# Merges, gathers, scalar order and first keys moved in a two-layer attention and feed-forward kernel

## The diff under test

- The 48 merges leave the router loop. They come after the slots are known, beside the scatters, together with two key tiles (KFRONT goes from 6 to 2); the other key tiles go through the expert loop.
- In attention zero ScalarE takes the exponential of unit m before the copy out of unit m-1 and the scaling of m; before, it took that of unit m+1 there.
- The gathers stand in decode 11 ahead of step 9; before, in decode 12 ahead of step 1.
- The keys of the first two heads are loaded at tile 12 of the query loop, their queries right behind it; before, both were loaded after the projection weights were split.
- ScalarE takes its part of that split at tile 10 of the query loop and VectorE its part at tile 12. A copy of the value scales (rvq) is read there, and the gathers' buffer has another place.

```diff
-KFRONT = 6
+KFRONT = 2
@@ sync
+                if t == 3 * NT // 4:
+                    sp.wait_ge(S["combined"], NT)
+                    for par in range(2):
+                        keys_in(par, par)
             for par in range(2):
                 sp.wait_ge(S[f"qt_saved{par}"], 16 * NT // 2)
+            queries_in(0, 0)
+            queries_in(1, 1)
             sp.wait_ge(S["wp_ready"], 2)
...
-            head_in(0, 0)
-            head_in(1, 1)
@@ gpsimd
-            between = {5: (6, sort_tokens), 12: (1, results_in)}
+            between = {5: (6, sort_tokens), 11: (9, results_in)}
@@ tensor
             for t in range(NT):
                 logits(t)
-                for n in range(3 * t, 3 * t + 3):
-                    merge0(n)
                 if t + 2 < NT:
                     token_turn(t + 2)
...
-            pe.wait_ge(S["merged"], E * WPARTS)
-            for t in range(KFRONT):
-                k_project(t)
-                if t:
-                    k_turn(t - 1)
+            k_project(0)
+            for n, (e, c) in enumerate(MERGES):
+                if n in (8, 12, 16, 20):
+                    k_project(1, parts=[n // 4 - 2])
+                if n == 28:
+                    k_turn(0)
+                rows = slice(2 * R * (e // 2), 2 * R * (e // 2) + 2 * R)
+                if n >= 4:
+                    pe.wait_ge(S["merged"], n - 3)
+                if n == 3:
+                    pe.wait_ge(S["slots_ready"], 1)
+                nc.tensor.matmul(bank((2, 3, 6, 0)[n % 4]), lA[rows, c * P:(c + 1) * P], lB[rows, e % 2, 0 if c < DC else 1],
+                                 start=True, stop=True).then_inc(S["merge_done"], 1)
@@ scalar
-            exp0(0)
             for m in range(4 * NT):
-                if m + 1 < 4 * NT:
-                    exp0(m + 1)
+                exp0(m)
                 if m:
                     turned0(m - 1)
                 scaled0(m)
...
+                if t == NT // 2 + 2:
+                    act.wait_ge(S["wp_scaled"], DC)
+                    nc.scalar.copy(wH1[:], wr[:]).then_inc(S["wp_hi"], 1)
+                    nc.scalar.copy(bpr[0:1, 0], bp[0:1]).then_inc(S["wp_hi"], 1)
             q_out(NT - 1)
-
-            act.wait_ge(S["wp_scaled"], DC)
-            nc.scalar.copy(wH1[:], wr[:]).then_inc(S["wp_hi"], 1)
-            nc.scalar.copy(bpr[0:1, 0], bp[0:1]).then_inc(S["wp_hi"], 1)
@@ vector
-            for t in range(KFRONT):
-                k_scale(t)
-                k_ints(t)
-                k_parts(t)
+            for n, (e, c) in enumerate(MERGES):
+                if n % (E * WPARTS // KFRONT) == 0:
+                    t = n // (E * WPARTS // KFRONT)
+                    k_scale(t)
+                    k_ints(t)
+                    k_parts(t)
+                dve.wait_ge(S["merge_done"], n + 1)
+                nc.vector.scalar_tensor_tensor(out=WM[:, e, c], in0=bank((2, 3, 6, 0)[n % 4]), scalar=2.0,
+                                               in1=WM[:, e, c], op0=ALU.mult, op1=ALU.add).then_inc(S["merged"], 1)
...
+                if t == 3 * NT // 4:
+                    dve.wait_ge(S["wp_hi"], 2)
+                    nc.vector.tensor_tensor(bpr[0:1, 1], bp[0:1], bpr[0:1, 0].bitcast(F32), ALU.subtract).then_inc(S["wp_ready"], 1)
+                    nc.vector.tensor_tensor(wL1[:], wr[:], wH1[:].bitcast(F32), ALU.subtract).then_inc(S["wp_ready"], 1)
             ended()
-            dve.wait_ge(S["wp_hi"], 2)
-            nc.vector.tensor_tensor(bpr[0:1, 1], bp[0:1], bpr[0:1, 0].bitcast(F32), ALU.subtract).then_inc(S["wp_ready"], 1)
-            nc.vector.tensor_tensor(wL1[:], wr[:], wH1[:].bitcast(F32), ALU.subtract).then_inc(S["wp_ready"], 1)
```

More of the change, by code:

```diff
@@ L170, in build @@
             with ExitStack() as s2:
+                yg = sb(s2, "yg", [P, YB, TOPK, D], F32)
                 bq = sb(s2, "bq", [P, D], F32)
@@ L179, in build @@
                 qts = sb(s2, "qts", [P, 2, D], BF16)
+                rvq = sb(s2, "rvq", [P, D], F32)
                 vii = sb(s2, "vii", [P, 2, D], I16)
@@ L183, in build @@
                 wL0 = sb(s2, "wL0", [P, DC, D], F32R)
-                yg = sb(s2, "yg", [P, YB, TOPK, D], F32)
                 bp = sb(s2, "bp", [P, D], F32)
@@ L393, in _ @@
                 k_ctx(t + 2)
-                if 0 < t < KFRONT - 1:
+                if t:
                     k_save(t - 1)
@@ L404, in _ @@
                 slots_in(j)
-            k_save(KFRONT - 2)
             weight_in(vW, "Wkv", D, "wv_in")
@@ L442, in _, with keys_in, queries_in, values_in @@
             weight_in(wr[:], "Wp", 0, "wp_in")
+            def keys_in(h, par):
+                for k in range(3):
+                    sp.dma_start(KS[HD * k:HD * (k + 1), par:par + 1], kt_d[k:k + 1, bass.ds(h * HD, HD)].rearrange("a d n -> d a n")).then_inc(S[f"head_in{par}"], 16)
+            def queries_in(h, par):
+                for k in range(3):
+                    sp.dma_start(QS[HD * k:HD * (k + 1), par:par + 1], qt_d[bass.ds(h * HD, HD)].rearrange("(a d) n -> d a n", a=1)).then_inc(S[f"head_in{par}"], 16)
+            def values_in(h, par):
+                sp.dma_start(VK[:, par:par + 1].rearrange("p a t d -> p a (t d)"),
+                             VI[:, bass.ds(h, 1)].rearrange("p a t d -> p a (t d)")).then_inc(S[f"vh_in{par}"], 16)
             for t in range(NT):
@@ L446, in _ @@
                              qts[:, t % 2].rearrange("p (c n) -> p c n", c=DC)).then_inc(S[f"qt_saved{t % 2}"], 16)
+                if t == 3 * NT // 4:
+                    sp.wait_ge(S["combined"], NT)
+                    for par in range(2):
+                        keys_in(par, par)
             for par in range(2):
                 sp.wait_ge(S[f"qt_saved{par}"], 16 * NT // 2)
+            queries_in(0, 0)
+            queries_in(1, 1)
             sp.wait_ge(S["wp_ready"], 2)
[L451 to L454, removed]
-            def values_in(h, par):
-                sp.dma_start(VK[:, par:par + 1].rearrange("p a t d -> p a (t d)"),
-                             VI[:, bass.ds(h, 1)].rearrange("p a t d -> p a (t d)")).then_inc(S[f"vh_in{par}"], 16)
-            head_in(0, 0)
-            head_in(1, 1)
             sp.wait_ge(S["v_cast"], NT)
@@ L469, in _ @@
                     sp.sem_inc(S["sp_passed"], 1)
-                    head_in(2 * j + 2 + par, par)
+                    keys_in(2 * j + 2 + par, par)
+                    queries_in(2 * j + 2 + par, par)
                     sp.wait_ge(S["pv_done"], UNROLL * j + NT * (par + 1))
@@ L749, in _, with k_project @@
             nc.tensor.matmul(bank(0)[:, NT * E:2 * NT * E], ones[:], chosen, start=True, stop=True).then_inc(S["counted"], 1)
[L751 to L759, removed]
+            pe.wait_ge(S["lora_in"], 32)
+            def k_project(t, v=0, parts=range(DC)):
+                if parts[0] == 0:
+                    pe.wait_ge(S[f"c_in{t % 2}"], 16 * (t // 2) + 16)
+                    if v:
+                        pe.wait_ge(S["v_added"], v)
+                    if t == 0:
+                        pe.wait_ge(S["wk_in"], 16)
+                    else:
+                        pe.wait_ge(S["kf_ready"], t)
+                for c in parts:
                     m = nc.tensor.matmul(bank(5), kC[:, t % 2, c * P:(c + 1) * P], kW[:, c], start=(c == 0), stop=(c == DC - 1))
-                m.then_inc(S["k_done"], 1)
+                if parts[-1] == DC - 1:
+                    m.then_inc(S["k_done"], 1)
             def k_turn(t):
@@ L1325, in _ @@
             straight()
-            def xn0(t):
+            for t in range(NT):
                 nc.vector.tensor_scalar(XN[:, t], X[:, t], mu[:, t:t + 1], rstd[:, t:t + 1],
                                         ALU.subtract, ALU.mult).then_inc(S["xn_ready"], 1)
[L1330 to L1349, removed]
+                if t == 1:
+                    dve.wait_ge(S["router_in"], 48)
+                    dve.wait_ge(S["gmerge"], 1)
+                    nc.vector.scalar_tensor_tensor(out=gF[:], in0=bank(5)[:, 0:DC * E].rearrange("p (c e) -> p c e", c=DC),
+                                                   scalar=2.0, in1=gW[:], op0=ALU.mult, op1=ALU.add).then_inc(S["gW_ready"], 1)
             ended()
@@ L1458, in _ @@
             ended()
+            dve.wait_ge(S["w_in"], 32 * E)
             def heads(x):
@@ L1608, in v_ints @@
                     dve.wait_ge(S["v_cast"], t - 1)
-                nc.vector.tensor_tensor(vii[:, t % 2], VF[:, t], rvb[:], ALU.mult).then_inc(S["vi_ready"], 1)
+                nc.vector.tensor_tensor(vii[:, t % 2], VF[:, t], rvq[:], ALU.mult).then_inc(S["vi_ready"], 1)
             dve.wait_ge(S["x_back"], 64)
+            ch.link(nc.vector.tensor_copy(rvq[:], rvb[:]))
             for t in range(6):
```

## What the kernel has to compute

```python
x = x + xattn0(layernorm(x), ctx, ctx, gamma)        # 8 heads, softmax over 512 positions
x = x + moe(layernorm(x))                            # router, best 2 of 8 experts, LoRA on router and experts
x = x + xattn1(layernorm(x), ctx)                    # q, k, v and probabilities rounded to 8 bits, 16 heads, 2048 x 2048
x = x + mlp(layernorm(x))                            # weights are lut[idx], 16 entries, inter 1376

# moe: the part that the merges belong to
out = einsum('th,eho->teo', x, W) + 2 * einsum('ter,eor->teo', einsum('th,erh->ter', x, A), B)
```

## Where the time went without the edit

| what | us |
|---|---|
| median time | 2180.75 |
| the profiled execution's own time | 2182.28 |
| its span | 2180.2 |
| VectorE starts the normalized tiles (XN) | 287.12 |
| GpSimd starts decode 5, in whose step 6 the scatters stand | 295.83 |
| first scatter | 378.95 |
| GpSimd goes on with decode 5 | 419.94 |
| GpSimd starts decode 11 | 734.37 |
| last expert store issued | 760.44 |
| GpSimd starts decode 12 | 790.81 |
| first gather | 794.97 |
| first key and query loads of attention one issued | 947.86 |
| first scores of attention one | 953.85 |

### Its profile

One profiled execution on the slowest core, in us unless ns is written; L12 is line 12 of the kernel. 1 busy time (PEld: TensorE's weight loads), 2 busy tenths in 40 slices (PEclk: granted clock), 3 DMA queues, 4 the chain that ended last, 5 costly groups with the idle time before them and its releaser, 6 DMA issues.

```text
span 2180.2 us, 37598 instructions
## 1 busy us (share of the span) xinstructions
PE 1834.0 (84%) x13990; PEld 1179.2 (54%) x13990; DVE 1562.1 (72%) x2705; ACT 1106.6 (51%) x1692; POOL 1808.4 (83%) x1167
## 2 busy tenths in 40 slices
PE   3888888599999807768888888888888889999997
PEld 1333354244444405536665656565666667777775
DVE  5888855566653438979999999999999574333333
ACT  3666611111111101369999999999999321112120
POOL 7999970899999988999999999999999999994000
PEclk9999965899999957779999999999999999999998
DMA  3444511834444335121011010110110011000002
GB/s 116 143 149 168 184 57 44 263 114 133 123 137 168 102 92 187 30 54 28 29 43 31 29 28 29 42 32 28 29 57 12 11 39 39 8 34 32 13 0 77
DMA packets 102398, 159.75 MB, mean 73 GB/s; under 512 B 43632, under 2 KB 45696, under 8 KB 101456
## 3 DMA queue, kind: packets, MB, share of 16 engines
q1 hardware_dynamic: 91856, 123.55, 17.8%
q0 software_dynamic: 10368, 33.83, 4.8%
HBM read 96.92 MB, written 58.33 MB: 71 GB/s over the span
## 4 chain that ended last, share of the span: by engine, by line
DVE 39%; PE 27%; POOL 18%; ACT 8%; issue 5%; DMA 1%; SPq 1%; DVEq 0%; ACTq 0%
DVE sc L1648 28%; POOL pick L539 10%; PE PS L283 6%; PE PS L285 6%; PE PS L284 6%; POOL dec L557 6%; ACT pr L1017 4%; PE PS L617 3%; DVE pt L1661 2%; ACT pr L1023 2%; PE PS L736 1%; POOL xs_scratch L569 1%; ACT PT L1030 1%; PE PS L723 1%; POOL dec L539 1%
## 5 line engine op out<-in xcount | busy, mean ns | idle before, releaser
L539 POOL TENSOR_SCALAR pick<-ix,lut 128x512 f32<-128x512 int32 (+1 forms) x495 | 1008.4, 2038 | 39.0
L557 POOL TENSOR_TENSOR dec<-dec,pick 128x512 f32<-128x512 f32 (+1 forms) x495 | 629.2, 1271 | 34.3
L1648 DVE TENSOR_SCALAR_CACHE_REDUCE sc<-PS,nsq 128x1024 f32<-128x1024 f32 x512 | 634.7, 1277 | 7.4 <-PE PS L921 7.4
L1178 ACT ACTIVATE ei<-sc,nb 128x2048 int16<-128x2048 f32 x256 | 522.4, 2041 | 20.3 <-DVE nb L1653 18.7
L921 PE MATMUL PS<-KS,QS 96*128 96x512 bf16 x1024 | 312.5, 387 | 91.5 <-DVE sc L1648 65.0
L932 PEld LDWEIGHTS PS<-idb,ei 128*128 128x128 bf16 x4096 | 244.6, 98 | 101.5 <-ACT ei L1178 39.1
L932 PE MATMUL PS<-idb,ei 128*128 128x128 bf16 x4096 | 274.0, 219 | 16.4 <-ACT pt L1186 15.1
L1186 ACT COPY pt<-PS 128x512 int32<-128x512 int32 x448 | 249.5, 617 | 0.3 <-PE PS L932 0.3
L945 PEld LDWEIGHTS PS<-VK,pt 128*128 128x128 f16 x4096 | 140.1, 96 | 60.2 <-issue 0.6
L1066 ACT COPY xT<-PS 128x512 f32<-128x512 f32 x39 | 22.9, 586 | 282.9 <-PE PS L796 282.9
L1096 ACT ACTIVATE sg<-PS 128x512 f32<-128x512 f32 (+1 forms) x44 | 26.3, 598 | 272.6 <-PE PS L285 272.6
(11 more groups left out here) (219 smaller groups left out, 3068.4 us busy)
## 6 DMA issues: line engine op xcount, KB each, us to landing
xs_scratch<-WM SPq DMA_DIRECT2D x39, 256.0 KB, 3.8
XN<-xs_scratch SPq DMA_DIRECT2D x39, 256.0 KB, 3.0
WM<-in_gup SPq DMA_DIRECT2D x8, 1024.0 KB, 7.6
ix<-in_idx POOLq DMA_DIRECT2D x30, 256.0 KB, 3.2
w_scratch<-dec POOLq DMA_DIRECT2D x30, 256.0 KB, 2.4
WR<-w_scratch SPq DMA_DIRECT2D x5, 1536.0 KB, 6.5
kt_scratch<-X SPq DMA_DIRECT2D x48, 128.0 KB, 3.1
KS<-kt_scratch SPq DMA_DIRECT2D x48, 128.0 KB, 2.7
```

Of the source, the lines that this page charges most:

```text
L539: return nc.gpsimd.tensor_scalar(dst, here, float(j), lut[:, j:j + 1], ALU.is_equal, ALU.mult)
L557: nc.gpsimd.tensor_tensor(value, value, pick[:, j % 3, 0:n], ALU.add).then_inc(S["pool_own"], 1)
L1178: nc.scalar.activation(ei[:, k % 2], sc[:, k % 4], ACT.Exp, bias=nb[:, k % 4:k % 4 + 1], scale=-1.0, accum_out=es[:, par, q:q + 1]).then_i ...
L1648: nc.vector.tensor_scalar(sc[:, k % 4, half * 1024:(half + 1) * 1024], score_slot(half), nsq[:, par, q:q + 1], FMAX, ALU.mult, ALU.min, ac ...
```

## On the chip

New time over old: 0.9641, so faster.

The changed kernel took 2104.07 us (median of 4 runs, 2096.43 to 2108.24) against 2180.13 us: a ratio of 0.9641, 95% interval 0.9605 to 0.9676. That is 76 us less. Every execution time from here on is the median of four runs or more. So the gains add up to more in the traces (81.6 us by the first scores) than in the median times (76 us).

A forecast was written before the change was run, and what follows sets the result against it. The prediction took the kernel up to attention one's first scores as a serial chain: 74 us saved at the gathers plus some 3 us from keys and split, 77 us in sum; 2106 us stated, between 2088 and 2137 us.

The forecast's parts named there:

- Attention zero: Stage ahead of routing: a unit falls from 3.78 to 3.35 us, over 64 units 27 us saved.
- Router loop: Loop ahead of the routing: it loses its merges, 2.01 us in each of 16 tiles, 32 us saved.
- The slots and the scatters: After the router loop: slots ready near 320 us, GpSimd at its scatters at about 317 us, 59 us earlier.
- The price in the expert loop: Expert loop, bounded by TensorE: four more key tiles at about 4.1 us each cost 16 us.
- The gathers: After the expert loop: results decide, GpSimd's place being near 708 us; gathers at about 721 us, 74 us saved.
- Keys and split: Query loop ahead of attention one: early keys and the projection weights split inside it save some 3 us more.
- The other side: Attention zero: 1 us added to each unit; into the expert loop: merges, key tiles at low clock; 2235 us, slower 0.02.

## Looking back

### Why the prediction was right, and where its steps missed

The forecast was 2106 us, 2088 to 2137; measured were 2104.07 us. Main cause of the outcome: ahead of attention one this kernel is one serial chain, and the change shortened it in three places without taking work out: 32.3 us in attention zero, 35.9 us in the router loop, 31.8 us between the experts' results and the gathers. Of these 100 us some 26 were given back: 6.4 in the routing, 2.5 where the scatters wait for GpSimd, 1.4 from the first scatter to the first turn of the expert loop, 15.4 in the expert loop. With the scalar order put back alone the kernel took 2128.84 us (+24.8), with merges and key tiles put back 2120.56 us (+16.5), with the gathers put back 2121.99 us (+17.9), with keys and projection split put back 2103.99 us (no difference in time). Added alone to the kernel before, the scalar order gave 34.1 us and the gathers' place 28.9 us. The interval of the changed kernel's time is some 8 us to each side; that +16.5 and +17.9 are real rests on the traces too, where the first gather came 14.7 and 19.1 us later.

- **Attention zero.** A unit is the work on one quarter of a token tile; there are 64. Forecast: a unit of 3.78 us falls to 3.35, 27 us saved, by the busy time of VectorE and TensorE in 110 us. Measured: 3.28 us on the mean, 32.3 us saved. The mechanism was right, the term 5 us too small: the 3.2 us of busy time a unit were nearly reached, and I had added too much for the engines' waiting on each other.
- **Router loop.** Forecast: 32 us, 2.01 us of merges on TensorE in each of 16 tiles. Measured: 68.2 - 32.3 = 35.9 us. A tile went from 4.57 to 2.45 us, which is 34 us, and the last merges on VectorE, which held the routing back for the remaining 2 us, went too. The stretch ahead of the first logits kept its 14.6 us.
- **The slots and the scatters.** The slots are the tokens' places by expert; routing computes them and GpSimd scatters by them. This step failed: I took the routing to be as long as before and GpSimd to be at its scatters ahead of the slots (317 against 320 us). Neither held. Routing grew from 14.1 to 20.5 us, because GpSimd now decodes beside it, and GpSimd came 2.8 us after the slots, at 319.71 us. With the old scalar order put back, GpSimd waits and the routing takes 14.1 us again: that shows the cause. The two terms above that were too small (5.3 and 3.9 us) and the two that were left out (6.4 us of routing, 2.5 us more from slots to scatter) cancel, so that the first scatter moved by 59.2 us where 59 were forecast. That agreement is luck.
- **The price in the expert loop.** Forecast 16 us for four more key tiles; measured 351.4 - 336.0 = 15.4 us, and with merges and key tiles put back the loop was 14.8 us shorter again.
- **The gathers.** GpSimd stops its decoding at a fixed step to fetch the experts' results. Forecast: the results decide and not GpSimd's place, 721 us. Measured 720.83 us, with GpSimd waiting 11.3 us. The move gives 29 us alone in the kernel before, but putting it back in the changed kernel costs only 19.1 us at the first gather: there the results come 42.4 us earlier than before and GpSimd's old place 55.1 us earlier, so less waiting is left to take away.
- **Keys and split.** The first keys are loaded, and the projection weights split into two parts, inside the query loop. Forecast 3 us. The trace leaves it 1.1 to 2.8 us, the time shows nothing: with both put back it was 2103.99 us.
- **Left over.** Gather to first scores fell by 7.4 us (158.9 to 151.5), 4.6 us of it also without the early keys, and the forecast had 3 us there. With the gathers moved alone the stretch is 5.8 us shorter than in the kernel before. That is beyond the spread between kernels whose instructions there are the same: 158.9 and 157.2 us with the old place of the gathers and the late keys, 151.5 to 153.2 us with both changed. Put back in the changed kernel, the old place of the gathers makes it 154.2 us, which is hardly beyond it. VectorE's busy time there is 128.4 and 128.2 us with the old place and late keys, 123.7 us with the gathers moved alone, 122.9 to 124.4 us with both changed. So the place of the gathers seems to matter to VectorE; what lengthens its instructions there was not tried.
- **The other side.** Two things were feared, at 104 us together: a scalar order that holds the scores back, and merges and key tiles that run at the low clock into the expert loop. The first did not come: the unit got shorter. Half of the second did: from 345 to 366.7 us the granted clock was 0.50 (1.2 GHz), and the last merge ended at 365.67 us, when the scattered rows landed at 365.70. The forecast that the merges fit beside the scatters held with no margin, and in the run with keys and split put back the merges were the later of the two.
- **The sum.** The steps of the forecast add up to 77 us, which leaves 2104 us; 2106 was stated. In the traces 81.6 us are gone by the first scores, and the median time shows 76. That the forecast is within 2 us of the median is in part luck.

The parts don't add up. Taken out one at a time they cost 24.8 + 16.5 + 17.9 = 59 us of 76; at each meeting point (slots with GpSimd's step, results with GpSimd's step) the later one counts, and taking away one part frees waiting time in another.

### What to carry to other kernels

In a chain of stages on several engines, look for work between two instructions of a cycle that could lie beside one of them: one moved call gave 34 us with not an instruction less. Where an engine with a program of its own has to stop at fixed steps for somebody else's work, its step and the work's readiness are a maximum; every change upstream wants that step set anew, and a part must be priced with the others in place. Work moved out of a loop to sit beside a transfer can push other work into the next stage: the router loop lost 36 us, and the four key tiles that made room for the merges put 15 us into the expert loop. The place beside the transfer is then full: here the merges end with the scatters, so work that is added to them, or scatters that get faster, would meet the merges.

### What the runs showed of the hardware

- A VectorE instruction beside a decoding GpSimd can take ten times its length: 1.82 us for a 128x16 TENSOR_TENSOR and 1.89 us for a 128x32 COPY, against 0.17 and 0.18 us with the old scalar order put back, where GpSimd stood still. The two end at 305.71 and 308.92 us, where GpSimd instructions end (305.68 and 308.88 us). The Trainium skill, page "SBUF — State Buffer", section "Who interferes with whom", says that a VectorE instruction with two SBUF inputs contends with a GpSimd instruction that reads SBUF, and that the one that comes second is blocked until the first is done. The trace agrees with it for the TENSOR_TENSOR in that it ends with a GpSimd instruction, but not in which one: it began at 303.89 us, under a GpSimd instruction that ended at 304.43 us, and ended with the next, so it was held longer than the rule would have it. The COPY has one input, so this sentence does not bear on it; no run shows what held it. Most instructions of the routing kept their length; all together the routing grew by 6.4 us over some 50 small instructions.
- GpSimd's decoding is later where VectorE is denser. In the five kernels with the new scalar order decode 5 began at 298.1 to 298.3 us, in the three with the old one at 295.1 to 295.8 us; VectorE's busy time in 110 us of attention zero was 106.25 us in the changed kernel and 92.62 us before. Which instructions hold GpSimd up was not tried.
- In the router loop of the changed kernel the granted clock stayed at half (1.2 GHz) although TensorE counts as busy without a break. From 244 to 250 us it was 1.00; from 250 to 258 us, where TensorE was busy 3.34 of 8 us, it was 0.61 on the mean. The stretch behind that (its length, then the busy time and instructions of PE, PEld, DVE, ACT and POOL, the granted clock, the DMA share and GB/s):

```profile
258.00:296.00 38.00, 38.00 (x188) 38.00 (x186) 11.75 (x22) 10.08 (x16) 36.06 (x23) 0.50 0.19 69
```

  Of each tile's 12 matmuls 8 move 8 columns each against 128x128 weights, and 4 are transposes of 128 columns; weight loads are recorded busy all the time as well. A busy share of 100% is thus no sign of the full clock.
